# A chunk pipeline through mixture, recall and second mixture, with PSUM banks handed over one by one

**Profile.** One profiled execution on the slowest core, in us unless ns is written; L12 is line 12 of the kernel. 1 busy time (PEld: TensorE's weight loads), 2 busy tenths in 40 slices (PEclk: granted clock), 3 DMA queues, 4 the chain that ended last, 5 costly groups with the idle time before them and its releaser, 6 DMA issues.

```text
span 327.8 us, 6860 instructions; the slowest of 8 cores (322.0 to 327.8 us)
## 1 busy us (share of the span) xinstructions
PE 279.9 (85%) x2615; PEld 138.2 (42%) x2615; DVE 198.2 (60%) x602; ACT 161.9 (49%) x310; POOL 51.9 (16%) x147
## 2 busy tenths in 40 slices
PE   8698747998999989969887999996979582999995
PEld 4353322235223323423633445553768361634453
DVE  1135979997689588712567456559965777534110
ACT  2124467985799499786325353531312110355531
POOL 3211021510500101010033021231120223111000
PEclk9979999998799799997859899999999955599998
DMA  6800560000000000000000000000000000000000
GB/s 175 286 12 0 144 189 2 4 0 2 2 2 2 0 3 2 2 0 2 1 2 0 0 3 1 2 0 0 3 2 2 0 3 0 0 0 2 12 4 21
DMA packets 5557, 7.27 MB, mean 22 GB/s; under 512 B 3930, under 2 KB 4380, under 8 KB 5268
## 3 DMA queue, kind: packets, MB, share of 16 engines
q1 hardware_dynamic: 5254, 6.72, 7.1%
q10 hardware_dynamic: 270, 0.11, 0.2%
HBM read 6.56 MB, written 0.27 MB: 21 GB/s over the span
## 4 chain that ended last, share of the span: by engine, by line
PE 58%; DVE 18%; issue 6%; ACT 5%; POOL 2%; DVEq 0%; POOLq 0%; ACTq 0%
PE bank L1205 10%; PE bank L1216 9%; DVE b_m L913 9%; PE bank L812 9%; PE bank L797 5%; PE bank L748 3%; ACT b_prob L899 3%; PE bank L781 2%; PE bank L1191 2%; PE bank L725 2%; PE bank L1177 1%; PE bank L1702 1%; PE bank L1590 1%; PE bank L1154 1%; PE bank L1638 1%
## 5 line engine op out<-in xcount | busy, mean ns | idle before, releaser
L899 ACT ACTIVATE b_prob<-bank 128x512 f32<-128x512 f32 (+1 forms) x152 | 80.9, 585 | 19.7 <-PE bank L797 18.5
L913 DVE TENSOR_REDUCE b_m<-bank 128x2 f32<-128x1024 f32 x64 | 74.6, 1220 | 8.2 <-PE bank L748 7.9
L1300 ACT ACTIVATE m_hidden<-bank 128x768 f32<-128x768 f32 (+1 forms) x48 | 35.4, 757 | 38.0 <-PE bank L1205 38.0
L812 PE MATMUL bank<-b_prob,v_all 128*9 128x256 f32 x512 | 42.3, 406 | 0.0
L1415 DVE TENSOR_TENSOR m_xg<-bank,m_xd 128x384 f32<-128x384 f32 (+1 forms) x36 | 18.7, 522 | 38.5 <-PE bank L1191 38.5
L797 PE MATMUL bank<-q_st,k_st 64*128 64x512 bf16 (+1 forms) x216 | 31.1, 325 | 5.0 <-ACT b_prob L899 4.2
L748 PE MATMUL bank<-k_st,q_st 64*128 64x512 bf16 x128 | 25.1, 393 | 5.3 <-DVE b_m L913 4.5
L1205 PE MATMUL bank<-m_xg,n_w 64*128 64x384 f32 (+1 forms) x96 | 22.7, 562 | 0.3 <-DVE m_xg L1415 0.3
L1205 PE MATMUL bank<-m_xg,d_w 64*128 64x384 f32 (+1 forms) x96 | 22.0, 525 | 0.0
L748 PEld LDWEIGHTS bank<-k_st,q_st 64*128 64x128 bf16 x128 | 6.3, 93 | 29.5 <-DVE b_m L913 18.0
L1216 PE MATMUL bank<-m_hidden,d_w 128*64 128x384 f32 (+1 forms) x96 | 17.9, 499 | 0.0
(11 more groups left out here) (311 smaller groups left out, 432.3 us busy)
## 6 DMA issues: line engine op xcount, KB each, us to landing
xt<-in_x SPq DMA_DIRECT2D x2, 1088.0 KB, 11.4
d_w<-in_L_ffn_rows SPq DMA_DIRECT2D x1, 520.0 KB, 12.1
d_last<-in_L_ffn_last SPq DMA_DIRECT2D x1, 520.0 KB, 15.3
n_w<-in_L_ffn_rows SPq DMA_DIRECT2D x1, 516.0 KB, 4.5
n_last<-in_L_ffn_last SPq DMA_DIRECT2D x1, 516.0 KB, 5.7
d_w<-in_L_ffn_w SPq DMA_DIRECT2D x1, 512.0 KB, 5.0
n_w<-in_L_ffn_w SPq DMA_DIRECT2D x1, 512.0 KB, 5.4
w_raw<-in_L_tok_W SPq DMA_DIRECT2D x1, 288.0 KB
```

Of the source, the lines that this page charges most:

```text
L812: last = nc.tensor.matmul(p_o[r:r + DH + 1, cols], v_all[:, y, 2 * j + e, :], prob[:, slot(e, y), cols], start=(t == 0 and half == 0), sto ...
L899: nc.scalar.activation(prob[:, U % RING, 0:w], p_s[:, U % S_RING, 0:w], ACT.Exp, scale=float(D) ** -0.5).then_inc(exp_done, 1)
L913: nc.vector.tensor_reduce(m3[:, pair, i // 2, i % 2], out, axis=AX.X, op=ALU.max).then_inc(freed_dve, 1)
L1300: nc.scalar.activation(hidden[:, n % HR, :, 0:width(k)], p_z[:, n % ZR, :, 0:width(k)], ACT.Relu).then_inc(relu_done, 1)
```

**Starting point.**

| what | before |
|---|---|
| time, median of 3 runs | 328.8 us (328.65 to 339.04) |
| the profiled execution | 329.64 us, span of its slowest core 327.8 us |
| busy over the span | PE 279.9, DVE 198.2, ACT 161.9, POOL 51.9 us |
| granted TensorE clock, 8 cores | 0.901 to 0.920 |
| first mixture's experts | from about 166 to 211 us |
| recall until the second mixture's first spread | from 211 to 276.5 us |
| second mixture's experts to the end | 276.5 to 328 us |
| the recall's six groups of matmuls in halves, 211 to 276.5 us | 5.5 + 5.3 + 4.4 + 4.4 + 4.2 + 3.8 = 27.6 us of PE |
| warm-up matmuls in the same stretch | 3.2 + 2.5 us of PE |

**Task.**

```python
h = h + attention(ln(h))                       # 8 heads, 1056 tokens
h = h + mixture1(ln(h))                        # E=16 experts, hidden 128, top 2
h = h + recall(ln(h))
h = h + mixture2(ln(h))                        # E=8 experts, hidden 256, top 2

def mixture(x):        # all experts are computed; the gates of all but two are 0
    w = softmax over the two best of (x @ gate_w + gate_b)
    y = sum_e w_e * (relu(x @ w1_e + b1_e) @ w2_e + b2_e)
    # mixture1 returns ln(x + y) * gamma + beta

def recall(emb):       # a scan over the tokens, state x (256) and rho (64 x 256)
    x_t = 0.97 * x + relu(v_prev @ Dx.T);  x_t /= max(sum|x_t|, 1e-12)
    a = rho @ x_t
    y = relu(ln(a) @ Dy.T) * relu(x_t)
    out = ln(y @ E.T)
    rho = 0.97 * rho + ln(v_prev) outer x_t
```

**Change tried.** Everything behind the attention is issued in one hand-ordered list for each engine. The steps of the three chunks through both mixtures and the recall are interleaved. Each PSUM bank has its own pair of counters, full and taken. Cut to its core:

```diff
+class Places:
+    def give(self, what, *banks):
+        self.at[what] = [(b, self.count[b]) for b in banks]
+        for b in banks:
+            self.count[b] += 1
+        return self.at[what]

# a norm: one subtraction and one product for a chunk of three tiles
-            for t in range(lo, hi):
-                op = nc.vector.tensor_scalar(xn[:, t, :, 0:D - 1], hid[:, t, 0:D - 1].unsqueeze(1).to_broadcast([P, 2, D - 1]), mean_of(norm, t), scale_of(norm, t),
-                                             ALU.subtract, ALU.mult)
+def norm_centre(g, norm, dve, k, rows, cen):
+    dve.wait_ge(norm["moments"], CHUNKS[k][1])
+    g.nc.vector.tensor_tensor(cen[:, tiles_of(k), :], rows[:, tiles_of(k), :], over(norm["mv"][:, :, 0], k, D), ALU.subtract).then_inc(norm["centred"], 1)
+def norm_enter(g, norm, dve, k, cen, out, cols, done):
+    dve.wait_ge(norm["rstd"], k + 1)
+    dve.wait_ge(norm["centred"], k + 1)
...
+    g.nc.vector.tensor_tensor(out[:, lo:hi, :, cols], cen[:, lo:hi, cols].unsqueeze(2).to_broadcast([P, hi - lo, 2, n]), scale, ALU.mult).then_inc(done, 1)

# a first layer takes two of the banks 0, 1, 2 in turn; ReLU one bank at a time
-        if n >= ZR:
-            pe.wait_ge(relu_done, n - ZR + 1)
+        uses = g.places.give(("first", self.m, u), b0, b1)
+        for b, n in uses:
+            if n:
+                pe.wait_ge(g.taken[b], n)
-            nc.scalar.activation(hidden[:, n % HR, :, 0:width(k)], p_z[:, n % ZR, :, 0:width(k)], ACT.Relu).then_inc(relu_done, 1)
+        g.nc.scalar.activation(self.hidden[:, u % HR, q, 0:width(k)], g.bank[:, b, 0:width(k)], ACT.Relu).then_inc(g.taken[b], 1)

# second bias: three products of 64 rows become one of 128
-                for a in range(PARTS):
-                    last = nc.tensor.matmul(p_y[0:D, 0:width(k)], ex["b2_part"][:, a, :], gT[:, cols_of(k)], start=False, stop=(a == PARTS - 1), skip_group_check=True)
+        g.nc.tensor.matmul(g.bank[:, y, 0:width(k)], self.ex["b2_part"][:, :], self.gT[:, cols_of(k)], start=False, stop=True, skip_group_check=True).then_inc(g.full[y], 1)

# recall: whole tiles in place of halves, three score tiles in one bank and one mask
-            for f in range(2):
-                for lo, hi in halves_of(rows):
-                    last = nc.tensor.matmul(p_s[lo:hi, 0:rows], u_all[:, f, t * P + lo:t * P + hi], u_all[:, f, span(t)], start=(f == 0), stop=(f == 1), skip_group_check=True)
+        for t in range(lo, hi):
+            rows, at = rows_of(t), (t - lo) * P
+            for f in range(2):
+                x = self.u_all[:, f, t * P:t * P + rows]
+                last = g.nc.tensor.matmul(g.bank[0:rows, b, at:at + rows], x, x, start=(f == 0), stop=(f == 1), skip_group_check=True)
+        for f in range(2):
+            last = g.nc.tensor.transpose(g.bank[:, b, f * P:f * P + P], self.u_all[:, f, t * P:t * P + P], g.eye[:, :])

# the values' own norm is worked out on GpSimd from the moments already there;
# the state is added up on VectorE in SBUF, a chunk at a time
-            nc.scalar.mul(state[:, t % 2, :, :].rearrange("p f d -> p (f d)"), p_r, DECAY ** -2).then_inc(held, 1)
+                op = g.nc.vector.scalar_tensor_tensor(new, got, DECAY ** -2, self.state[:, t - 1, :], ALU.mult, ALU.add)

# the order on TensorE, from the list (every spread uses bank 3 alone)
+            recall.turn_v(pe, 1, 7)
+            one.first(pe, 21, 0, 1)
+            recall.weigh(pe, 1, 6)
+            recall.drive(pe, 1, 5, 7)
+            recall.weigh(pe, 2, 6)
+            one.spread(pe, 23, 3)
+            one.second(pe, 19, 4)
+            recall.add_up(pe, 1, 5)
+            one.first(pe, 22, 2, 0)
...
+            recall.turn_la(pe, 1, 5)
+            two.spread(pe, 1, 3)
+            two.first(pe, 0, 0, 1)
+            recall.core(pe, 1, 5, 6)
+            two.first(pe, 1, 2, 0)
...
+            recall.answer(pe, 2, 5)
+            two.bias(pe, 0, 4)
```

More of the change, by code:

```diff
@@ L43 @@
 EINS = 16
+GROWS = D + 3 * EINS
 OJ, OI = 4, D // 4
@@ new lines, with fused_stage, _ @@
+LEVELS, XR, HR = 9, 4, 4
+def fused_stage(g, attention, first, second, one):
+    nc = g.nc
+    with ExitStack() as c:
+        recall = Recall(g, c)
+        two = Mixture(g, c, second, False, recall, one)
+        block = c.enter_context(nc.Block())
+        @block.gpsimd
+        def _(pool):
+            attention["gpsimd"](pool)
+            pool.wait_ge(g.cleared, 1)
+            one.prepare(pool)
+            one.root(pool, 0)
+            one.keep_plain(pool, 0)
+            one.add_beta(pool, 0)
+            one.split(pool, 0)
+            one.root(pool, 1)
+            one.root(pool, 2)
+            two.prepare(pool)
+            recall.prepare(pool)
+            one.add_beta(pool, 1)
+            one.keep_plain(pool, 1)
+            one.add_beta(pool, 2)
+            one.keep_plain(pool, 2)
+            one.split(pool, 1)
+            one.split(pool, 2)
+            recall.f_root(pool, 0)
+            recall.v_root(pool, 0)
+            recall.values(pool, 0)
+            recall.f_root(pool, 1)
+            recall.v_root(pool, 1)
+            recall.values(pool, 1)
+            recall.a_root(pool, 0)
+            recall.r_root(pool, 0)
+            recall.f_root(pool, 2)
+            two.root(pool, 0)
+            recall.v_root(pool, 2)
+            recall.values(pool, 2)
+            two.split(pool, 0)
+            recall.a_root(pool, 1)
+            recall.r_root(pool, 1)
+            two.root(pool, 1)
+            recall.a_root(pool, 2)
+            two.split(pool, 1)
+            recall.r_root(pool, 2)
+            two.root(pool, 2)
+            two.split(pool, 2)
+        @block.tensor
+        def _(pe):
+            attention["tensor"](pe)
@@ new lines, in _ @@
+            one.gates(pe, 0, 3)
+            recall.late_weights(pe, 5)
+            one.spread(pe, 0, 3)
+            recall.last_weights(pe, 5)
+            one.spread(pe, 1, 3)
+            attention["wait_joined"](pe)
+            one.first(pe, 0, 0, 1)
+            one.turn(pe, 1, 5)
+            one.spread(pe, 2, 3)
+            one.first(pe, 1, 2, 0)
+            attention["wait_divided"](pe)
+            one.second(pe, 0, 4)
+            one.spread(pe, 3, 3)
+            one.first(pe, 2, 1, 2)
@@ new lines, in _ @@
+            one.logits(pe, 1, 5)
+            one.spread(pe, 4, 3)
+            one.first(pe, 3, 0, 1)
+            one.second(pe, 1, 4)
+            one.spread(pe, 5, 3)
+            one.first(pe, 4, 2, 0)
+            one.second(pe, 2, 4)
+            one.first(pe, 5, 1, 2)
+            one.spread(pe, 6, 3)
+            one.second(pe, 3, 4)
+            one.turn(pe, 2, 5)
+            one.first(pe, 6, 0, 1)
+            one.spread(pe, 7, 3)
+            one.logits(pe, 2, 5)
+            one.second(pe, 4, 4)
@@ new lines, in _ @@
+            one.first(pe, 7, 2, 0)
+            one.second(pe, 5, 4)
+            one.gates(pe, 1, 5)
+            one.second(pe, 6, 4)
+            one.spread(pe, 8, 3)
+            one.second(pe, 7, 4)
+            one.gates(pe, 2, 5)
+            one.spread(pe, 9, 3)
+            one.bias(pe, 0, 4)
+            one.first(pe, 8, 1, 2)
+            one.spread(pe, 10, 3)
+            one.out(pe, 0, 5)
+            one.spread(pe, 11, 3)
+            one.first(pe, 9, 0, 1)
+            one.second(pe, 8, 4)
@@ new lines, in _ @@
+            one.spread(pe, 12, 3)
+            one.first(pe, 10, 2, 0)
+            one.second(pe, 9, 4)
+            one.spread(pe, 13, 3)
+            one.first(pe, 11, 1, 2)
+            one.second(pe, 10, 4)
+            one.spread(pe, 14, 3)
+            one.first(pe, 12, 0, 1)
+            one.second(pe, 11, 4)
+            one.first(pe, 13, 2, 0)
+            one.spread(pe, 15, 3)
+            one.second(pe, 12, 4)
+            recall.turn_v(pe, 0, 5)
+            one.spread(pe, 16, 3)
+            one.first(pe, 14, 1, 2)
@@ new lines, in _ @@
+            recall.drive(pe, 0, 5, 6)
+            one.spread(pe, 17, 3)
+            one.first(pe, 15, 0, 1)
+            one.spread(pe, 18, 3)
+            one.second(pe, 13, 4)
+            recall.add_up(pe, 0, 5)
+            one.spread(pe, 19, 3)
+            one.second(pe, 14, 4)
+            one.spread(pe, 20, 3)
+            one.second(pe, 15, 4)
+            one.first(pe, 16, 2, 0)
+            one.bias(pe, 1, 4)
+            one.first(pe, 17, 1, 2)
+            one.out(pe, 1, 5)
+            one.first(pe, 18, 0, 1)
@@ new lines, in _ @@
+            recall.spread_rate(pe, 0, 6)
+            one.spread(pe, 21, 3)
+            one.first(pe, 19, 2, 0)
+            one.second(pe, 16, 4)
+            one.second(pe, 17, 4)
+            one.first(pe, 20, 1, 2)
+            one.second(pe, 18, 4)
+            recall.turn_x(pe, 0, 5)
+            recall.turn_x(pe, 1, 6)
+            recall.turn_x(pe, 2, 7)
+            recall.store(pe, 0, 5)
+            recall.score(pe, 0, 6)
+            recall.store(pe, 1, 5)
+            one.spread(pe, 22, 3)
@@ new lines, in _ @@
```

(289 more changed lines are left out.)

1636 lines of the change are left out of this document (801 added, 835 removed).

**Estimate beforehand.** TensorE was taken to bound the mixtures, a chain of waits the recall. Behind an unchanged 166 us, TensorE work of 42.3 + 41.5 + 30.5 = 114 us plus 22 us of waits gave 302 us, range 290 to 318.

**After the run.** The kernel now needs 4.9% less time.

The kernel after takes 312.69 us (median of 4 runs, 311.90 to 313.26) against 328.89 us before: 16.2 us less, a ratio of 0.9508 with a 95% interval of 0.9479 to 0.9537. The forecast was 302 us with a range of 290 to 318, so the side and the range held, and 16.2 of the forecast 27 us came. The profiled execution took 313.26 us, the span of its slowest core 311.4 us.

The account below looks back on a forecast made before the run.

Parts of the forecast that it names:

- the sum: TensorE's remaining work behind about 166 us, mixtures and recall: 42.3 + 41.5 + 30.5 = 114 us.
- warm-ups: In the recall: 5.7 us of warm-up matmuls go from TensorE's 50.0 us.
- whole tiles should halve: Recall's products in halves, 27.6 us, run the same columns twice; whole tiles halve them, 13.8 us less.
- the mixtures' matmul time: In the two mixtures TensorE is the bound, busy 42.3 of 45 us and 46.5 of 51.5 us.
- 5 us off the second mixture: Second mixture's TensorE time: about 5 us less, which it spends at half clock behind the thin stretch.
- The hand-overs: Mixed part: in-order lists make late recall inputs hold expert matmuls; about 22 us added for some forty hand-overs.
- The single spread bank: In the recall: single-bank round trips of about 1 us on 36 spreads, part of the slower case.
- the forecast's case of 336 us: Recall hand-overs block TensorE's list nearly as now, idling lowers the clock over a mixture: 336 us; chance of slower 0.06.

**Why the prediction was right in side and range, and short in size.**

**The main cause: the overlap of the blocks.** Before, TensorE waited through the recall; now the mixtures' matmuls stand there in its list. TensorE's idle time behind 166 us fell from 23.2 to 8.5 us, which is 14.7 of the 16.6 us that the part lost. With every new step kept but put back into about the old order the kernel took 343.0 us; with only the second mixture put behind the recall, 343.5 us; with all three blocks in a row, 377.1 us; all against 312.7. These kernels wait more and are also longer at half clock (47.8 us in the old order and 58 us with the second mixture behind the recall, behind 211 us, against 17.1), so the 30 us of the order hold both. The new steps by themselves gave no gain: in about the old order they took 14 us more than the old ones (343.0 against 328.5 us), with 20.5 us more at half clock, so the 14 us aren't the steps' price alone.

**Where the sum put the gain: on work, and it came from waiting.** The forecast took 24.5 us off TensorE's busy time (138.8 to 114 us, for whole tiles, warm-ups and clock) and left the waiting about as it was, 22 us where before had 23.2. Measured were 136.9 us busy, 2 us less, and 8.5 us idle, 14.7 us less. So two errors stood against each other, 23 us too little work and 13.5 us too much waiting, and that the time fell into the range is in part luck. Overlap was named as what the change does, but the gain that the sum counted was removed work, and that hardly came.

**The step that failed: "whole tiles should halve" the recall's products, 13.8 us less.** In the kernel after they are busy for 26.3 us whole and 24.5 us with halves put back, and with halves it took 308.5 us, 4 us less than with whole tiles. The mistake can be seen in the rows of before: 68 score matmuls of 278 ns make 18.9 us, and their line is busy for 5.5 us, 3.4 times less, where a group issued whole in the same stretch has 2.1 times less:

```profile
L1638 PE MATMUL bank<-k_rate_q,k_picks 128*128 128x96 f32 (+1 forms) x24 | 3.2, 277 | 1.3 <-issue 1.3
```

Matmuls whose outputs lie in different halves of the rows run side by side, so the second half was nearly free, and a count of instructions or columns doesn't give the cost. The Trainium skill states in "TensorEngine Tiling (Array Packing)", Key Properties, that different tiles of the array can load weights and multiply in parallel. The runs agree: at full clock the recall's store of one tile took 0.66 us in four records of 128 output rows and 0.40 us in eight of 64, which start in twos 7 ns apart.

**A term that was missing: alternation.** The forecast took the mixtures' matmul time over from before, 42.3 and 46.5 us. Before issued two first layers, then two second layers; the new lists mostly issue one of each in turn, since three banks hold no two first layers of two banks each. With pairs put back for 16 of the 48 units the kernel took 310.0 us, 2.7 us less, at 0.19 us a unit. An estimate for the other 32 units, by the same 0.19 us, is 6 us more; that wasn't run. The traces allow rather less for the 24 units of the first mixture: their first and second layers are busy for 39.8 us before and 41.8 us after, 2 us more. The same section of the Trainium skill states that a change of the tiling mode drains TensorE; the chain agrees, as a second layer alone shows 0.80 us and two together 1.44 us.

**The low clock: taken off, and still there.** The forecast took 5 us off the second mixture for the half clock behind the thin stretch. The thin stretch, in which TensorE waits for the recall, became shorter but stayed: VectorE's list is full from 228.3 to 236.7 us with norms of three stages, TensorE stands for 2.66 us, and the clock is at 0.50 from 235.9 to 253.0 us. Twelve matmuls put into that wait shortened the half clock to 10.2 us and the time by about 3 us, to 309.4 us; the clock fell all the same, so the wait isn't its only cause.

**The hand-overs: over-priced.** For waits in the mixed part 22 us were added; TensorE idled for 8.5 us in all. The single spread bank, at about 1 us a spread a term of the forecast's case of 336 us, cost no wait that the trace shows, and TensorE's waits for the ReLUs, one bank at a time, add up to 0.8 us.

**What to carry to other kernels.**

When stages that wait stand between stages that are bound by TensorE, interleave them first; here the order was worth 30 us, and the rewritten steps in the old order brought no gain. When you forecast such a change, keep two sums, one of the work and one of the waiting, and say for each what it loses. Price a matmul group by the busy time of its line, never by count times mean: that product is about twice the busy time for whole tiles here and three to four times for halves, and where it is that high, the matmuls already run side by side, and joining them into larger ones may lose. Keep matmuls of one shape together while interleaving, for each change between first layers (64*128) and second layers (128*64) had a price of about 0.19 us, and let the in-order list of the second busiest engine carry the work that TensorE waits for first.

**What the runs showed of the hardware.**

- f32 products of 64 columns cost less in two halves of 64 output rows than whole: the store's 32 whole matmuls were busy for 4.7 us, its 64 in halves for 3.3 us; the answer's 4.4 against 3.0 us. At 128 columns it is even: the score's 4.5 against 4.3 us.
- The single records show how. At full clock whole matmuls start 112 ns apart, with 64 columns (the store) as with 128 (the score). In halves they start in twos, 7 ns apart, and the next two 58 ns later with 64 columns and 102 to 109 ns later with 128. So the whole matmul gets nothing back for its narrower operand. Weight loads are busy for 4.0 of the store's 4.7 us whole and for 2.6 of 3.3 us in halves; that they set the pace is a guess.
- The turn cost 2.3 us as 16 whole `transpose` instructions and 4.1 us as matmuls with the identity in halves; which of the two differences counts wasn't tried.
- A half clock lasted far longer than the wait ahead of it: TensorE stood for 2.66 us, and was then busy for 14.0 of the 16 us from 236 to 252 us, with the clock at 0.50 until 253.0 us. Filling the wait with matmuls didn't keep the clock up; it fell 2.9 us later and came back 4.0 us earlier.
- A change between first layers (64*128) and second layers (128*64) cost 0.19 us: two units took 3.30 us in turn and 2.93 us in pairs, at full clock.
